# K's rotation on GpSimd: two products of 256 columns in place of four of 128

**Trace summary.** The page is one execution under the profiler, slowest core; times in us unless marked ns, Lnnn a source line. Parts: engine busy times, 40 slices in busy tenths (PEclk is TensorE's granted clock), DMA queues, the critical chain, the costliest instruction groups (busy, mean ns, idle before and its releaser), DMA issues.

```text
span 467.8 us, 5820 instructions
## 1 busy us (share of the span) xinstructions
PE 434.3 (93%) x2084; PEld 201.2 (43%) x2084; DVE 263.1 (56%) x442; ACT 197.7 (42%) x378; POOL 199.8 (43%) x272
## 2 busy tenths in 40 slices
PE   0599998498999999999999999999999999999995
PEld 0344443144444444444444444444444444444442
DVE  6799988999997656331424366334422444331416
ACT  4867556745958423544410125542121413343510
POOL 6059999432470634205605764204980440004600
PEclk9999999799999999999999999999999999999999
DMA  8950222242412250000007000000000050000002
GB/s 299 317 194 1 92 90 90 105 166 90 181 45 69 66 182 0 1 0 2 24 0 248 0 1 0 1 0 0 1 1 1 0 181 1 1 0 1 1 0 90
DMA packets 15388, 29.74 MB, mean 64 GB/s; under 512 B 1536, under 2 KB 1536, under 8 KB 15360
## 3 DMA queue, kind: packets, MB, share of 16 engines
q1 hardware_dynamic: 15360, 29.38, 18.9%
HBM read 25.18 MB, written 4.19 MB: 63 GB/s over the span
## 4 chain that ended last, share of the span: by engine, by line
PE 71%; POOL 10%; DVE 7%; issue 5%; ACT 4%; DMA 1%; SPq 0%; DVEq 0%; POOLq 0%; ACTq 0%
PE ring_b L1150 30%; PE ring_a L1150 22%; PE ring_b L1207 9%; PE ring_b L1208 9%; POOL kcos L435 2%; POOL ksin L436 2%; DMA raw<-w_in_t 1%; POOL krn L445 1%; POOL kv_sum L458 1%; PE turn L1125 1%; DVE msum L858 1%; DVE wi_lo L798 1%; POOL kv_or_y L439 1%; POOL kv_or_y L440 1%; DVE gate_work L934 1%
## 5 line engine op out<-in xcount | busy, mean ns | idle before, releaser
L1150 PE MATMUL ring_a<-xt_hi,wg 128*128 128x512 f16 x192 | 73.7, 384 | 1.6 <-ACT gate_work L605 1.6
L1150 PE MATMUL ring_a<-xt_lo,wg 128*128 128x512 f16 x192 | 73.8, 384 | 0.0
L1150 PE MATMUL ring_b<-xt_hi,wu 128*128 128x512 f16 x192 | 73.1, 381 | 0.0
L1150 PE MATMUL ring_b<-xt_lo,wu 128*128 128x512 f16 x192 | 73.0, 380 | 0.0
L1208 PE MATMUL ring_b<-wd,fu_lo 128*128 128x512 bf16 x192 | 72.8, 379 | 0.0
L605 ACT ACTIVATE gate_work<-ring_a,ngs 128x512 f32<-128x512 f32 x48 | 32.9, 684 | 94.4 <-PE ring_a L1150 94.4
L1207 PE MATMUL ring_b<-wd,fu_hi 128*128 128x512 bf16 x192 | 72.8, 379 | 0.0
L940 DVE TENSOR_TENSOR fu_lo<-gate_work,fu_hi 128x512 f16<-128x512 f32 x36 | 24.9, 692 | 68.1 <-ACT fu_hi L611 68.1
L1150 PE MATMUL ring_b<-wi_hi,xt_hi 128*128 128x512 f16 x128 | 49.5, 387 | 0.3 <-DVE kv_or_y L884 0.3
L1150 PE MATMUL ring_b<-wi_lo,xt_hi 128*128 128x512 f16 x128 | 49.5, 387 | 0.0
L1150 PE MATMUL ring_b<-wi_hi,xt_lo 128*128 128x512 f16 x128 | 49.5, 387 | 0.0
(11 more groups left out here) (128 smaller groups left out, 755.4 us busy)
## 6 DMA issues: line engine op xcount, KB each, us to landing
x_in<-x SPq DMA_DIRECT2D x16, 256.0 KB, 3.6
raw<-x SPq DMA_DIRECT2D x16, 256.0 KB, 3.0
out<-yy SPq DMA_DIRECT2D x16, 256.0 KB, 2.1
raw<-w_in_t SPq DMA_DIRECT2D x3, 1024.0 KB, 6.6
raw<-gate_w SPq DMA_DIRECT2D x3, 1024.0 KB, 5.9
raw<-up_w SPq DMA_DIRECT2D x3, 1024.0 KB, 5.3
raw<-down_w SPq DMA_DIRECT2D x3, 1024.0 KB, 5.4
raw<-w_out_t SPq DMA_DIRECT2D x1, 1024.0 KB, 5.0
```

The costliest lines, as they stand in the source:

```text
L1150: last = pe.matmul(dst, lhs, rhs, start=start and n == 0, stop=stop and n == len(terms) - 1)
```

**Timings so far.**

- time, median of 3: 468.8 us (468.08 to 469.41)
- profiled execution: its time, its span: 469.43 us, 467.8 us
- TensorE busy: 434.3 us (93%)
- VectorE busy: 263.1 us (56%)
- ScalarE busy: 197.7 us (42%)
- GpSimd busy: 199.8 us (43%)
- GpSimd's share of the chain that ended last: 10%
- DMA, mean: 64 GB/s

**Task.**

```python
# x: (2, 1024, 512); D = 512, I = 1536; weights scaled, biases drawn
xn = layernorm(x)
Q, K, V = split(xn @ W_in.T + b_in)                  # 512 columns each
Q, K = rope(Q), rope(K)                              # the first 256 columns are rotated:
#   k0' = k0 * cos - k1 * sin ;  k1' = k1 * cos + k0 * sin   (128 pairs, 128 frequencies)
A = sum_over_tokens( K / max(|K|, 1e-12) * V )       # one row of 512 for each of the 2 sequences
s = (A * Q) @ W_out.T + b_out + xn
f = ((silu(xn @ e4m3(gate_w) * gs) * (xn @ e4m3(up_w) * us)) @ e4m3(down_w)) * ds
out = x + s * silu(f)
```

**Modification.** K's tile is viewed as two halves of 128 columns. Before, each half was multiplied by the cosine row and by the sine row on its own, four instructions of 128 x 128. Now one instruction multiplies both halves by the cosines and one by the sines, 128 x 256 each, and the table is given as `[P, 2, 128]` with a stride of zero over the axis of the halves, so its 128 values are read twice. The products land in the same places; the subtraction, the addition and the waits are as they were, and the count that the subtraction waits for is reached after two instructions of the tile and not four.

```diff
                 k = kk[:, t % NK, 0:ROT].rearrange("p (a f) -> p a f", a=2)
-                c, s = cost[:, t % TPB, :], sint[:, t % TPB, :]
-                for a in range(2):
-                    done(pool.tensor_tensor(kcos[:, a, :], k[:, a, :], c, ALU.mult))
-                    n = done(pool.tensor_tensor(ksin[:, a, :], k[:, a, :], s, ALU.mult))
+                c = cost[:, t % TPB:t % TPB + 1, :].broadcast_to([P, 2, HALF])
+                s = sint[:, t % TPB:t % TPB + 1, :].broadcast_to([P, 2, HALF])
+                done(pool.tensor_tensor(kcos[:, :, :], k, c, ALU.mult))
+                n = done(pool.tensor_tensor(ksin[:, :, :], k, s, ALU.mult))
                 norm_k(t)
                 pool.wait_ge(pool_done, n)
```

**Forecast.** GpSimd was taken to set the pace in the first eight K and V tiles, with TensorE full only from 123 us. Saving 2.4 us there, less a small loss behind, left 2.0 us: 468.8 - 2.0 = 466.8 us, range 465.2 to 469.0.

**After the run.** Run time stayed within half a per cent, down by 0.33%.

The changed kernel took 467.52 us (median of 14 runs, 466.61 to 469.46), the kernel before 469.2 us (14 runs, 468.08 to 470.26). The ratio is 0.9967, 95% interval 0.9954 to 0.998: faster by 1.7 us by the medians and by 1.5 us by the ratio.

The account below looks back on a forecast made before the run.

Parts of the forecast that it names:

- Eight tiles of 0.30 us: GpSimd, first eight K tiles: two products of 256 (1.38 us) replace four of 128 (1.68 us), saving 2.4 us in all.
- The stretch: GpSimd, first eight tiles: one product per tile lasts 0.90 not 0.45 us while VectorE works; this 0.45 us stays.
- The loss behind 80 us: VectorE and ScalarE handing over rounded weights, 80 to 123 us: shifting engine phases lose 0.4 us, leaving 2.0 of 2.4 us.
- The rival: GpSimd's wide products: zero stride or longer hold makes each 1.05 us, ending about 472.2 us; slower by over 0.3%: chance 0.10.

**Why the prediction was right, and where it was off.**

**What bounds the kernel.** The prediction said that GpSimd sets the pace in the first eight tiles, that what it saves there brings everything behind it forward, as TensorE is full only from 123 us, and that the same saving in the last eight tiles gives nothing. That held. From its first K product to its last K rotation in the first eight tiles, called the stage here, GpSimd has no wait in any trace. With the wide products in those eight tiles alone the kernel took 467.94 us against 469.57 us (ratio 0.9966, the whole gain); with them in the last eight tiles alone it took 469.79 us (ratio 1.0). In the latter GpSimd waited 24.4 us for K from VectorE where it had waited 22.8 us, and 0.6 us longer in two other places: nearly all that it saved it waited.

**The main cause.** A float32 product or addition on GpSimd costs a fixed 0.14 us beside its columns in these traces, and the change takes 16 such instructions out of the stage that GpSimd bounds. Start to start, products of 64, 128 and 256 columns take 0.28, 0.41 and 0.69 us and an addition of 512 takes 1.23 us: a line of 0.14 us plus 2.1 ns a column. With each product cut in two instead (32 instructions more over the same columns) the kernel took 474.56 us, 5.0 us more, and the stage 54.95 us instead of 49.91 us: 0.16 us for each instruction. With two products in place of four the stage took 47.85 us: 2.06 us less, 0.13 us for each of the 16, where 16 x 0.14 = 2.2 us were there to be saved.

By the Trainium skill, GPSIMD Engine Reference, section 3.1, a two-input instruction was measured at about 2.6 cycles for each element; at the page's 1.2 GHz that is 2.17 ns (an estimate from that page's figures). The 2.1 ns of this case come close.

**The sum.** The products were forecast at 0.69 us and measured 0.69 us. Eight tiles of 0.30 us, 2.4 us, was a term that was too large: the stage gave 2.06 us. It did not come tile by tile either. From the first product to the first write of the running sum (two tiles) 11.05 us became 9.44 us, so 1.61 us came there, where the fixed price of the four instructions saved is 0.6 us and the rest is fewer stretches; the next interval stayed (7.40 and 7.42 us), one grew (6.52 to 6.80 us), the three after it gave 0.30 or 0.31 us each (the last of them 6.43 to 6.13 us), and the final one gave back 0.17 us (4.93 to 5.10 us). The other term, 0.4 us taken off for what lies behind the stage, was seen in no trace with the wide products. That 2.0 us, their difference, stands so close to the 2.06 us of the stage is therefore luck in part.

**The stretch.** The prediction took one stretch of 0.45 us a tile, a product that lasts longer while VectorE works, to stay. Measured against the shortest length of each form, all instructions of GpSimd in the stage together were 12.8 us too long in the kernel before and 13.0 us in the second trace of the changed one (13.8 us in the first, with its instruction of 2.93 us). So it is 1.6 us a tile and not 0.45, and in all it stayed; its 0.2 us more is what the stage lacks of the 2.2 us. With each product cut in two it was 13.9 us. It moved to other instructions: in the steady tiles the running sum grew from 1.27 to 1.72 us, and the power that makes 1/|K| shrank from a stretched 1.01 us to 0.55 us. That the total stays nearly the same was found and not explained.

**The loss behind 80 us.** The prediction wanted 0.4 us to be lost between 80 and 123 us. No trace with the wide products in the first eight tiles shows that. From the end of the stage to a full TensorE there were 43.86 us in the kernel before, 43.86 us with the wide products in those tiles alone, and 42.9 us in both traces of the changed kernel and in the one with 256 table values side by side. The difference is one meeting of VectorE and GpSimd. In the kernel before VectorE lost it, and its pair (two instructions in one row, x2) took 2.24 us:

```profile
108.30 2.24 DVE L866 SCALAR_TENSOR_TENSOR wd<-yy,msum 128x512 bf16<-128x512 bf16 x2
108.47 1.52 POOL L515 TENSOR_TENSOR fu_lo<-gate_work,fu_hi 128x512 f16<-128x512 f32 x1 [3.18 <-ACT fu_hi L611]
```

In the changed kernel GpSimd lost it, with the same 0.17 us between the two starts:

```profile
108.04 1.28 DVE L866 SCALAR_TENSOR_TENSOR wd<-yy,msum 128x512 bf16<-128x512 bf16 x2
108.21 2.13 POOL L515 TENSOR_TENSOR fu_lo<-gate_work,fu_hi 128x512 f16<-128x512 f32 x1 [3.17 <-ACT fu_hi L611]
```

VectorE is on the chain there and GpSimd is not, so the second outcome is about 0.95 us shorter. It does not need the wide products: with them in the last eight tiles alone, so that all before this point is as in the kernel before, GpSimd lost this meeting too. That trace has 43.44 us because it came to this meeting 29.64 us after its stage and not 29.08 us: at another meeting 21 us earlier VectorE's pair took 2.24 us and not 1.28 us:

```profile
87.22 2.24 DVE L872 SCALAR_TENSOR_TENSOR wu<-yy,msum 128x512 f16<-128x512 bf16 x2
87.34 1.58 POOL L521 TENSOR_TENSOR fu_lo<-gate_work,fu_hi 128x512 f16<-128x512 f32 x1 [3.65 <-ACT fu_hi L617]
...
108.64 1.28 DVE L872 SCALAR_TENSOR_TENSOR wd<-yy,msum 128x512 bf16<-128x512 bf16 x2
108.81 2.13 POOL L521 TENSOR_TENSOR fu_lo<-gate_work,fu_hi 128x512 f16<-128x512 f32 x1 [3.17 <-ACT fu_hi L617]
```

Whether the change makes either outcome more frequent was not tried.

**The rival.** The strongest way to a slower kernel was that reading the table through a stride of zero, or a longer hold against VectorE, would make a product last 1.05 us and not 0.69 us. With 256 values side by side in its place the product that is not stretched was as long (0.68 us to the next start) and the stage the same (47.88 us). The stride costs nothing that shows. A longer hold would show in the stretches, and their total hardly grew (12.8 to 13.0 us).

**The time.** Forecast were 466.8 us, 2.0 us less than before; measured were 467.52 us against 469.2 us, 1.7 us by the medians, ratio 0.9967 (0.9954 to 0.998). A second set of the same kernel gave 0.9985 (0.9967 to 1.0003), and both sets together 1.53 us. The traces add up otherwise. The second one of the changed kernel has a span 2.2 us shorter than that of the kernel before: 2.06 us from the stage and 0.95 us from the meeting at 108 us, less 0.84 us because its first product began at 30.15 us and not at 29.31 us, as the first weights landed late. The first one is 1.2 us shorter, with a start at 30.30 us and the instruction of 2.93 us in its stage. That the late landing belongs to the changed kernel isn't shown: the kernel with 256 table values side by side has as many instructions and began at 29.18 us. How often either happens over all runs, and so why their medians are only 1.5 us apart, stays open.

**What to carry to other kernels.**

Count small instructions on GpSimd where it sets the pace: here each cost 0.14 us beyond its columns, as much as 67 columns of float32, and a repeated operand could be read through a stride of zero at no cost that showed. First find the stage in which the engine never waits; the same saving in a stage where it waits for K was worth nothing. Read such a gain from the stage's own start to its own end, since the start of a stage and the collisions behind it move a single run by as much as the gain.

**What the runs showed of the hardware that was not expected.**

Who waits when VectorE and GpSimd meet is not settled by the order of their starts alone. With VectorE 0.17 us ahead in both traces, its pair took 2.24 us in one and 1.28 us in the other, and GpSimd's instruction 1.52 and 2.13 us. With VectorE 0.12 us ahead at about 87 us, the kernel before has 1.28 us for VectorE's pair and 2.18 us for GpSimd's instruction, and the kernel with the wide products in the last eight tiles alone, the same up to that point, 2.24 and 1.58 us:

```profile
87.42 1.28 DVE L866 SCALAR_TENSOR_TENSOR wu<-yy,msum 128x512 f16<-128x512 bf16 x2
87.54 2.18 POOL L515 TENSOR_TENSOR fu_lo<-gate_work,fu_hi 128x512 f16<-128x512 f32 x1 [3.65 <-ACT fu_hi L611]
```

By the Trainium skill, SBUF — State Buffer, section "SBUF: two separate sides", the two share a pair of ports as an exclusive lock; whichever starts first holds it for a whole instruction, and the other is blocked entirely. The rows fit the whole instructions: GpSimd's two lengths at either meeting differ by 0.61 and 0.60 us, where one instruction of VectorE's pair lasts 1.28 / 2 = 0.64 us. They do not fit an order of starts that decides, since GpSimd had started before the second instruction of the pair in all four and went ahead of it in two alone.

A GpSimd instruction of 128x1 lasted 2.93 us in one trace, while VectorE ran four whole instructions one after another until 47.82 us, and 0.52 us at the same place in the next trace of the same kernel. So it seems that a waiting GpSimd can be passed by several instructions of VectorE in a row. What decides it was not tried.
